# Records scattered during the third layer, and one table of 1024-byte rows for its rows and the result

### Which function is being tuned?

```python
edge_index   = jnp.stack([src, dst])
edge_index_t = jnp.stack([src, dst], axis=1)      # the last layer sums into src
h = relu(layernorm(x)); x = x + relu(segment_sum(h[src], dst) @ W + b)             # layer 0
h = relu(layernorm(x)); g = h + segment_sum(h[src], dst)
x = x + h @ Wres + bres + relu(g @ W1 + b1) @ W2 + b2                              # layer 1
h = relu(layernorm(x)); x = x + typed_attention(h, src, dst, node_type, edge_type) # layer 2
h = relu(layernorm(x)); x = x + leaky_attention(h, target=src, source=dst)         # layer 3
return x
```

### What was edited?

The tables `x3` and `out` become one table `out` of 1024-byte rows: the first half of a row is layer 3's input, the second half the result. Layer 1 stores each half by a transfer of its own, in pieces of 512 bytes. Layer 2 copies its rows on ScalarE (`l2_twice`) into both halves of a row of `row2` and scatters them once. Layer 3 gathers and scatters by half rows: the records hold doubled indices, and the result goes to place plus one. The record scatters move from the placing stage into layer 2. The orders of the placing stage and of layer 2 are set anew on all engines.

```diff
+    halves = out.rearrange("n (k d) -> (n k) d", k=2)
...
-    row2 = view([P, 2, T, D])
+    row2 = view([P, 2, T, 2 * D])
...
         def second_done(eng):
-            all_landed(eng, rec_scat, NGE)
...
         def third_done(eng):
+            all_landed(eng, rec_scat, NGE)
...
-            sweep(NGE, [(1, 0, load_keys), (1, 0.494, load_h1e), (2, 1.731, load_x2n), (2, 3.494, store_h2),
-                        (1, 3.494, store_kinds)])
+            sweep(NGE, [(2, 0, load_x2n), (1, 0.789, load_keys), (1, 1.365, load_h1e), (2, 2.875, store_h2),
+                        (1, 2.875, store_kinds)])
...
             def store_x3(q):
-                for target in (x3, out):
-                    sp.dma_start(rows(target, q), xo[:, q % 4]).then_inc(x3_out.sem(q), 16)
+                for half in range(2):
+                    sp.dma_start(rows(out, q)[:, :, half * D:(half + 1) * D], xo[:, q % 4]).then_inc(x3_out.sem(q), 16)
...
-            sweep(NGE, [(1, 0, scatter_h1), (1, 3.138, scatter_rec)])
+            sweep(NGE, [(1, 0, scatter_h1)])
...
             def scatter_x3(g):
-                need(pool, E2["row"], g)
+                need(pool, E2["twice"], g)
-                for target in (x3, out):
-                    scatter(target, sidx[:, g, :], row2[:, g % 2], x3_scat.sem(g))
-            sweep(NGE, [(1, 0, gather_src2), (1, 0.394, gather_dst2), (1, 7.42, scatter_x3)])
+                scatter(out, sidx[:, g, :], row2[:, g % 2], x3_scat.sem(g))
+            sweep(NGE, [(1, 0, gather_src2), (1, 0.398, gather_dst2), (1, 4.053, scatter_rec), (1, 4.825, scatter_x3)])
...
-                gather(x3, gidx[:, b, 0:4], xs[:, b], S3["src"][b].sem)
+                gather(halves, gidx[:, b, 0:4], xs[:, b], S3["src"][b].sem, 2 * NP - 1)
...
-                scatter(out, sidx3[:, b, :], row[:, b], S3["scat"][b].sem)
+                scatter(halves, sidx3[:, b, :], row[:, b], S3["scat"][b].sem, 2 * NP - 1)
...
+            own.step(nc.vector.tensor_single_scalar(ends[:], ends[:], 1, ALU.logical_shift_left))
...
-            sweep(NGE, [(2, 0, place_hots), (2, 1.586, place_rank), (2, 1.89, place_pick), (1, 2.372, b1_stats),
-                        (1, 2.648, b1_shift), (1, 2.648, types)])
+            sweep(NGE, [(2, 0, place_hots), (1, 1.065, b1_stats), (2, 1.481, place_rank), (1, 1.714, b1_shift),
+                        (2, 1.89, place_pick), (1, 1.89, types)])
...
-                nc.vector.tensor_tensor(out=row2[:, g % 2], in0=y2[:], in1=x2r[:, g % 3], op=ALU.add).then_inc(E2["row"].sem, 1)
+                nc.vector.tensor_tensor(out=row2[:, g % 2, :, 0:D], in0=y2[:], in1=x2r[:, g % 3], op=ALU.add)\
+                  .then_inc(E2["row"].sem, 1)
...
-                own.step(nc.vector.tensor_copy(place4[:, b, :], place3[:, b, :]))
+                own.step(nc.vector.tensor_scalar(place4[:, b, :], place3[:, b, :], 1.0, None, ALU.add))
...
-            sweep(NGE, [(2, 0, place_sofar), (2, 0.749, place_turned), (1, 1.691, b1_std), (1, 2.441, b1_norm)])
+            sweep(NGE, [(2, 0, place_sofar), (2, 0.434, place_turned), (1, 0.83, b1_std), (1, 1.128, b1_norm)])
...
+            def l2_twice(g):
+                need(act, E2["row"], g)
+                copy(row2[:, g % 2, :, D:2 * D], row2[:, g % 2, :, 0:D], E2["twice"])
...
-            sweep(NGE, [(2, 0, place_count), (2, 0.006, place_turn), (2, 0.739, place_look)])
+            sweep(NGE, [(2, 0, place_turn), (2, 0, place_count), (2, 0.507, place_look)])
...
-            sweep(NGE, [(1, 0, turn_s), (1, 0.33, l2_key), (1, 0.344, turn_d), (1, 0.663, l2_value),
...
+            sweep(NGE, [(1, 0, turn_s), (1, 0.254, l2_value), (1, 0.383, turn_d), (1, 0.55, l2_key),
...
```

More of the change, by code:

```diff
@@ L122, in gnn @@
     assert NGN == 2 * NGE and NGE > 5 and NGN <= P
-    x1e, h1, h1e, x2n, h2, h2n, x2e, x3, rec, gates, kinds, hot_e, hot_n = (
-        scratch[n] for n in ("x1e", "h1", "h1e", "x2n", "h2", "h2n", "x2e", "x3", "rec", "gates", "kinds", "hot_e", "hot_n"))
+    x1e, h1, h1e, x2n, h2, h2n, x2e, rec, gates, kinds, hot_e, hot_n = (
+        scratch[n] for n in ("x1e", "h1", "h1e", "x2n", "h2", "h2n", "x2e", "rec", "gates", "kinds", "hot_e", "hot_n"))
+    halves = out.rearrange("n (k d) -> (n k) d", k=2)
     ctx = ExitStack()
@@ L161, in gnn @@
         sentinel = sb("sentinel", [1, 2], I32)
-        ROOM = 42900
+        ends = sb("ends", [P, NT, 2], I32); posi = sb("posi", [P, NT], I32)
+        ROOM = 42312
         arena = sb("arena", [P, ROOM])
@@ L214, in gnn @@
         NC = -(-2 * NT // P)
-        ends = view([P, NT, 2], I32)
         lo = view([P, NT]); hi = view([P, NT]); digit = view([P, NT], I32); keyf = view([P, NT])
@@ L222, in gnn @@
         pick = view([P, 2, NHI]); pickr = view([P, 2, 2, 2 * P])
-        pos0 = view([P, 2, 2]); rank = view([P, 2, 2]); posi = view([P, NT], I32)
+        pos0 = view([P, 2, 2]); rank = view([P, 2, 2])
         tycol = view([P, NC * P]); tyrow = view([P, NC, P]); tyhot = view([P, K, NC, P], BF16)
@@ L241, in gnn @@
         aS = view([P, G]); vA = view([P, G]); agg2 = view([P, 2, G]); nrm = view([P, G]); gm = view([P, K, G])
-        o2 = view([P, T, D]); y2 = view([P, T, D]); gain = view([P, 2, T, D]); row2 = view([P, 2, T, D])
+        o2 = view([P, T, D]); y2 = view([P, T, D]); gain = view([P, 2, T, D]); row2 = view([P, 2, T, 2 * D])
         n_out = Norm("n_out")
@@ L284, in gnn @@
         E2.update(zip("g gm u ubg ubgc var3 sd3".split(), (old.again(NGN) for old in B2.values())))
+        E2["twice"] = Signal(sem("e2_twice"))
         E2.update(zip("ln3 y row cs cd ck cv".split(), (E1[n].again(NGE) for n in ("t", "td", "tdc", "agg", "u", "uc", "z"))))
         src2, dst2, x2_back = src1.again(NGE, T), ring("dst2", 5, T), h1_back.again(NGE, 1)
-        gate_2, type_in, x3_scat = keys_in.again(NGE, 1), ring("type_in", 3, 4), rec_scat.again(NGE, 2 * T)
+        gate_2, type_in, x3_scat = keys_in.again(NGE, 1), ring("type_in", 3, 4), src0.again(NGE, T)
         four = 16 * T
@@ L496, in load_x2e @@
                 sp.dma_start(x2r[:, g % 3], rows(x2e, g)).then_inc(x2_back.sem(g), 16)
-            sweep(NGE, [(1, 0, load_types), (1, 0.961, load_gate2), (1, 1.356, load_x2e)])
+            sweep(NGE, [(1, 0, load_types), (1, 0.667, load_gate2), (1, 1.736, load_x2e)])
             sp.wait_ge(Q["sent"].sem, 32)
@@ L532, in _, with gather @@
             const(select(headT[:], ALU.is_ge, DK - 1, [[-1, P]], DK, 0.0))
-            def gather(table, index, dst, done):
+            def gather(table, index, dst, done, bound=NP - 1):
                 for t in range(T):
@@ L537, in gather, with scatter @@
                                             in_offset=bass.IndirectOffsetOnAxis(ap=index[:, t:t + 1], axis=0),
-                                            bounds_check=NP - 1, oob_is_err=False).then_inc(done, 16)
-            def scatter(table, index, src, done):
+                                            bounds_check=bound, oob_is_err=False).then_inc(done, 16)
+            def scatter(table, index, src, done, bound=NP - 1):
                 for t in range(T):
                     pool.indirect_dma_start(out=table, out_offset=bass.IndirectOffsetOnAxis(ap=index[:, t:t + 1], axis=0),
-                                            in_=src[:, t, :], in_offset=None, bounds_check=NP - 1,
+                                            in_=src[:, t, :], in_offset=None, bounds_check=bound,
                                             oob_is_err=False).then_inc(done, 16)
@@ L606, in scatter_x3, with scatter_rec @@
             def scatter_x3(g):
-                need(pool, E2["row"], g)
+                need(pool, E2["twice"], g)
                 pool.sem_inc(pool_turn, 1)
-                for target in (x3, out):
-                    scatter(target, sidx[:, g, :], row2[:, g % 2], x3_scat.sem(g))
-            sweep(NGE, [(1, 0, gather_src2), (1, 0.394, gather_dst2), (1, 7.42, scatter_x3)])
+                scatter(out, sidx[:, g, :], row2[:, g % 2], x3_scat.sem(g))
+            def scatter_rec(g):
+                need(pool, Q["pos"], 2 * g + 1)
+                landed(pool, rec_scat, g - 2)
+                pool.sem_inc(pool_turn, 1)
+                for t in range(g * T, (g + 1) * T):
+                    pool.indirect_dma_start(out=rec, out_offset=bass.IndirectOffsetOnAxis(ap=posi[:, t:t + 1], axis=0),
+                                            in_=ends[:, t, :], in_offset=None).then_inc(rec_scat.sem(g), 16)
+            sweep(NGE, [(1, 0, gather_src2), (1, 0.398, gather_dst2), (1, 4.053, scatter_rec), (1, 4.825, scatter_x3)])
             third_done(pool)
@@ L618, in gathers3 @@
                 pool.sem_inc(pool_turn, 1)
-                gather(x3, gidx[:, b, 0:4], xs[:, b], S3["src"][b].sem)
-                gather(x3, gidx[:, b, 4:8], xd[:, b], S3["dst"][b].sem)
+                gather(halves, gidx[:, b, 0:4], xs[:, b], S3["src"][b].sem, 2 * NP - 1)
+                gather(halves, gidx[:, b, 4:8], xd[:, b], S3["dst"][b].sem, 2 * NP - 1)
```

(25 more changed lines are left out.)

### What did one profiled run look like?

The page is one execution under the profiler, slowest core; times in us unless marked ns, Lnnn a source line. Parts: engine busy times, 40 slices in busy tenths (PEclk is TensorE's granted clock), DMA queues, the critical chain, the costliest instruction groups (busy, mean ns, idle before and its releaser), DMA issues. The chain is left out here.

```text
span 3831.9 us, 54284 instructions
## 1 busy us (share of the span) xinstructions
PE 3046.0 (79%) x12508; PEld 1723.8 (45%) x12508; DVE 2844.7 (74%) x10374; ACT 2041.1 (53%) x4310; POOL 2645.9 (69%) x2573
## 2 busy tenths in 40 slices
PE   6888888666758888869999999999999465555654
PEld 4666664222224555534444444444454243333432
DVE  8899998788877999976777677667777465555554
ACT  4677776454435555544444444444444365555553
POOL 7666664777777777765666666666665577777775
PEclk8899998667658999979999999999999666666566
DMA  5777775777777999972222222222222122222221
GB/s 188 235 243 244 245 245 200 223 236 236 231 238 243 323 328 336 340 271 71 58 74 78 68 81 81 71 82 75 81 84 67 36 48 47 48 48 48 47 47 34
DMA packets 407541, 572.70 MB, mean 149 GB/s; under 512 B 155859, under 2 KB 163623, under 8 KB 407223
## 3 DMA queue, kind: packets, MB, share of 16 engines
q1 hardware_dynamic: 325687, 432.74, 35.0%
q0 software_dynamic: 81536, 136.49, 12.6%
HBM read 327.51 MB, written 259.65 MB: 153 GB/s over the span
## 5 line engine op out<-in xcount | busy, mean ns | idle before, releaser
L536 POOL DMA_INDIRECT arena<-mem_h,idx x588 | 627.0, 1066 | 387.0 <-DVE n_out_mv L643 203.0
L1135 ACT ACTIVATE arena<-bank 128x512 f32<-128x512 f32 (+3 forms) x686 | 380.9, 574 | 503.8 <-PE bank L1434 187.4
L536 POOL DMA_INDIRECT arena<-in_xt,idx x392 | 398.9, 1018 | 192.0 <-issue 116.0
L542 POOL DMA_INDIRECT mem_h<-arena,sidx x392 | 398.2, 1016 | 181.2 <-issue 150.2
L1345 PE MATMUL bank<-ident,arena 128*128 128x128 f32 x1764 | 323.4, 314 | 250.9 <-ACT arena L1300 201.8
L536 POOL DMA_INDIRECT arena<-mem_x,arena x392 | 393.4, 1004 | 124.8 <-issue 122.7
L1345 PEld LDWEIGHTS bank<-ident,arena 128*128 128x128 f32 x1764 | 237.4, 160 | 413.0 <-ACT arena L1300 234.9
L1355 PE MATMUL bank<-W,arena 128*128 128x128 f32 x1960 | 401.1, 317 | 0.0
L906 DVE SCALAR_TENSOR_TENSOR arena<-arena 128x512 f32<-128x512 f32 (+1 forms) x490 | 311.5, 686 | 42.2 <-ACT arena L1135 42.2
L1355 PEld LDWEIGHTS bank<-W,arena 128*128 128x128 f32 x1960 | 312.6, 217 | 51.1 <-issue 50.4
L1135 ACT ACTIVATE arena<-arena 8x1024 f32<-8x1024 f32 x147 | 113.6, 773 | 413.9 <-DVE arena L949 297.8
(11 more groups left out here) (240 smaller groups left out, 7281.8 us busy)
## 6 DMA issues: line engine op xcount, KB each, us to landing
mem_h<-arena SPq DMA_DIRECT2D x196, 256.0 KB, 5.5
arena<-mem_x2n SPq DMA_DIRECT2D x196, 256.0 KB, 5.0
arena<-in_x SPq DMA_DIRECT2D x98, 256.0 KB
arena<-mem_gates SPq DMA_DIRECT2D x98, 256.0 KB, 5.2
mem_x2n<-arena SPq DMA_DIRECT2D x98, 256.0 KB
arena<-mem_h1e SPq DMA_DIRECT2D x98, 256.0 KB, 5.4
mem_h2n<-arena SPq DMA_DIRECT2D x98, 256.0 KB
arena<-mem_h2n SPq DMA_DIRECT2D x98, 256.0 KB
```

The costliest lines, as they stand in the source:

```text
L536: pool.indirect_dma_start(out=dst[:, t, :], out_offset=None, in_=table, in_offset=bass.IndirectOffsetOnAxis(ap=index[:, t:t + 1], axis=0), ...
L542: pool.indirect_dma_start(out=table, out_offset=bass.IndirectOffsetOnAxis(ap=index[:, t:t + 1], axis=0), in_=src[:, t, :], in_offset=None, ...
L1135: nc.scalar.activation(dst, src, func, **kw).then_inc(done.sem, 1)
```

### What were the times without the change?

| what | before |
|---|---|
| median of 3 runs | 3830.41 us (3830.4 to 3836.46) |
| profiled execution: its own time, its span | 3833.68 us, 3831.9 us |
| layer 0 / placing / layer 1 / layer 2 / layer 3 (by the slices of the page and the windows, roughly) | to 640 / to 1150 / to 1720 / to 2960 / to 3832 us |
| busy over the span: PE, DVE, ACT, POOL | 79%, 74%, 53%, 69% |
| record scatters, in all | 196, 192.8 us busy, mean 984 ns |
| last records scattered; last `place_pick` | between 1125 and 1150; between 1100 and 1125 us |
| record scatters from 900 to 1000 us | 40, that is ten groups |
| DMA traffic from 1150 to 1175 us, then to 1200 us | 51 GB/s, then 286 GB/s |

### Did it help?

Run time went down by 3.6%.

The changed kernel takes 3694.07 us (median of 4 runs, 3682.45 to 3694.27) against 3830.4 us before: ratio 0.9637, 95% interval 0.9612 to 0.9662. That is 136 us less, outside the forecast range of 3705 to 3808 us. The profiled execution took 3693.97 us, its span is 3692.1 us.

The account below looks back on a forecast made before the run. The prediction took GpSimd to bound placing and layer 3, DMA layer 1 and TensorE layer 2. It summed 3830 - 64 (placing pace) - 20 (record trail) + 8 (layer 1 stores) = 3754 us, predicting 3755, range 3705 to 3808.

Parts of the forecast that it names:

- TensorE bounds layer 2, 547 of 560 us busy: Layer 2: TensorE sets its time and GpSimd's transfer count stays the same, so no change.
- The copy and the new orders of layer 2 "as 0, give or take 12": Layer 2: the copy fits in on ScalarE, busy 261 of 560 us; new orders cost 0, give or take 12 us.
- 64 us for the pace: Placing: without record scatters a group takes 8.7 us, 1.3 less over 49 groups, about 64 us less.
- 20 us for the trail of records: End of placing: records trail the last pick by some 30 us; most of that, say 20 us, goes.
- VectorE is next in line: Placing: with GpSimd needing about 5.3 us a group, VectorE's busy 7.9 us plus part of its TensorE waits gives 8.7.
- the loads of x2n: Placing: SyncE's one queue puts them behind loads waiting for row scatters, and VectorE waits for x2n; no separate size.
- 8 us for stores in 512-byte pieces: Layer 1, bound by DMA: stores in 512-byte instead of 2 KB pieces, 51 MB in all, add only 8 us.
- The forecast's way to a slower kernel: Layer 1: strided stores take twice as long, 150 us more, ending near 3896 us; slower given 0.09.
- Layer 3, no change: Layer 3: GpSimd keeps its 588 transfers and is the bound, 313 in 440 us; no change.

### Why was the prediction wrong?

The forecast was 3755 us, and 3694 us was measured. The main cause of the gap is layer 2, which fell from 1244.2 to 1184.0 us; the forecast had it at no change.

- **The step that failed: "TensorE bounds layer 2, 547 of 560 us busy".** In layer 2 a closed loop set the period: a group's variance, GpSimd's gather that waits for it, eight result scatters queued behind that gather, their landing, VectorE's row step that waits for it, and the next group's variance. The trace of before shows turns of 26.4 us in the mean, in which nothing waits for TensorE between VectorE's row step and the variance. Setting the scatters 4.83 instead of 7.42 groups behind the gathers, and nothing else, took the kernel before from 3835.1 to 3767.6 us and layer 2 to 1181.6 us. The forecast counted GpSimd's transfers there (as many as before), took the new orders as 0, and did not look where the scatters stand in GpSimd's order, though the diff shows 7.42 becoming 4.825.
- **Why TensorE looked like the bound.** Part of its busy time was matmuls at the lower clock, inside the loop's turn. In layer 2 of before, the value projection's matmuls have the shape of the key projection's and a mean of 778 against 592 ns (lines by form: operation, shapes, count, busy us, mean ns):

```profile
L1505 PE MATMUL bank<-arena,Wv 128*128 128x512 f32 x282 | 177.2, 778 | 0.0
...
L1505 PE MATMUL bank<-arena,Wk 128*128 128x512 f32 x282 | 128.7, 592 | 0.0
```

  Two groups of six of them, with the granted clock of the same stretches (the number before the last two), show why:

```profile
2053.02 2.84 PE L1505 MATMUL bank<-arena,Wv 128*128 128x512 f32 x6
...
2079.06 4.54 PE L1505 MATMUL bank<-arena,Wv 128*128 128x512 f32 x6
```

```profile
2053.00:2055.90 2.90, 2.90 (x8) 1.17 (x8) 2.29 (x5) 2.13 (x3) 2.38 (x2) 1.00 0.15 45
...
2079.00:2083.60 4.60, 4.60 (x9) 1.76 (x9) 2.29 (x5) 2.21 (x3) 3.61 (x4) 0.63 0.16 43
```

  Of the two levels, 2.4 and 1.2 GHz, the first group ran at the higher, and the second for most of its time at the lower, after TensorE had waited 1.06 us for VectorE. The excess of the value projection is 48.5 us of the layer's busy time (177.2 against 128.7). The layer had the lower clock for 102 us before, for 51 us after, and for 41 us with the scatters' place changed alone. After the change the value projection takes 592 ns, and the query projection, now the slow one, 694 ns:

```profile
L1512 PE MATMUL bank<-arena,Wq 128*128 128x512 f32 x288 | 158.7, 694 | 0.0
...
L1512 PE MATMUL bank<-arena,Wv 128*128 128x512 f32 x282 | 128.7, 592 | 0.0
```

  With the loop open TensorE does come to bound the layer: with the scatters' place changed alone it is busy 1181.1 of 1181.6 us, and the attention sums follow at 24.3 us, or at 26.0 us in the groups in which the clock fell.
- **The copy and the new orders of layer 2 "as 0, give or take 12"** held for the copy and for four engines: with the old orders of TensorE, VectorE, ScalarE and SyncE put back into the changed kernel, and the copy still in it, it took 3690.9 us. It failed for the fifth, GpSimd, whose new place for the scatters is the gain above.
- **Placing, 64 us for the pace and 20 us for the trail of records** (those still being scattered after the last pick, the step with which VectorE finds an edge's place), both from moving the records off GpSimd: 64.8 us and 17.2 us were measured, and the picks came at 8.63 us a group against 8.7 forecast. The trail was right; that the pace came out so close was luck. With the records moved but the old orders of placing, the picks went at 9.83 us a group against 9.95 before, 6 us in all, and layer 1 began at 1149.9 us, against 1174.6 us before and 1094.7 us in the changed kernel: moving them alone gives 25 of the 80 us, 16 of them in the trail and 6 in the pace. With the record scatters back in placing and all new orders kept, layer 1 began at 1174.6 us as before, so moving them is necessary. GpSimd was full in the kernel before (262 us busy and 76 us in the gaps between its transfers, of 350 us), but "VectorE is next in line" left out a second limit at nearly the same pace, the order of the engines among themselves, with GpSimd busy 135 of 350 us and the picks still at 9.83 us a group. SyncE's new order gave about 16 us of the rest and the orders of TensorE, VectorE and ScalarE 39 us. The forecast had the loads of x2n, the rows that VectorE normalizes there, wait in SyncE's queue behind loads that wait for GpSimd's row scatters. Before, SyncE's waits from 700 to 1050 us were instead for ScalarE's normalization, whose rows it stores:

```profile
SPq L427 <- ACT arena L1126: 194.1, 35, 11.0
```

  With the records moved and SyncE's old order VectorE waited 15.8 us for x2n in that window, with the new one not at all. Which wait of the compute engines held the remainder is not settled. The stretch that the forecast read for placing, 900 to 1250 us, also held some 100 us of layer 1; from 700 to 1050 us VectorE was busy 8.1 us a group, not 7.9.
- **Layer 1, 8 us for stores in 512-byte pieces**: this cost came out as nothing; the layer took 524.8 us before and 525.1 us after. The forecast's way to a slower kernel, these stores taking twice as long, did not come about.
- **Layer 3, no change**: 747.3 and 751.2 us.

So of the 140 us, about 60 belong to the place and number of the result scatters in GpSimd's order, and about 80 to the records' move and the new orders of placing: the move alone gives 25, the orders alone nothing, both together 80. The single table is not needed for layer 2's 60 us: eight scatters a group at the new place gave as much. What it does is make room for the records there. After the change GpSimd spends 1.11 us on a transfer in layer 2 (804 us for 724) and 0.30 us on the gap, so 20 transfers a group, with both sets of scatters and the records, would take it about 28 us, above the period of 24.7; that is an estimate, and no run has it. With four scatters left at the old place, the changed kernel took 3711.1 us, 17 us more.

### What carries over to other kernels?

An engine that is 98% busy does not have to be the bound: compare matmuls of one shape in the same stretch, and where their means differ by a third, read the granted clock of the slow ones, and look which wait of another engine comes back in every group. Where an in-order queue mixes work for old groups with requests that wait for new ones, write down the loop of waits and add up one turn; the offset in the order decides whether the loop is closed. When one limit is lifted, test whether a second stands at the same pace before counting on the next busy time.

### What did the runs show of the hardware?

In layer 2 six matmuls of one shape (128x512 f32) took 2.84 us in a stretch with a granted clock of 1.00, and 4.54 us in one with 0.63. So TensorE's busy time depends on the clock, and a rising busy share need not be more work.

In placing the granted clock was 0.69 from 700 to 1050 us before, with TensorE busy 229 of 350 us on 552 matmuls, and 0.89 after, busy 209 us on 646. The levels are 1.2 and 2.4 GHz, so these are means of both. The look-up matmuls (128x392 f32) fell from a mean of 789 ns before to 595 ns. All runs with the old compute orders lie low: 0.69 before, 0.60 with only layer 2's scatters moved, which leaves placing as it was, 0.68 with the records gone, 0.66 with SyncE's new order as well. Those with all new orders lie high, 0.82 with the records still in placing and 0.89 without. What SyncE's order gave thus came with no higher clock. Whether the higher clock is part of the 39 us of the compute orders, or only goes along with it, no run tells apart.

An indirect transfer of 128 rows holds GpSimd about as long for 8-byte records (984 ns before, 1078 ns in layer 2) as for scattered rows of 512 bytes (991 to 1119 ns) or 1024 bytes (1097 ns): here the count is what costs.
